# Reordering the fold products, their transfers and the last contraction in the tail of a ViT block

## The edit

On the DMA queue the read back of the up fold is issued before the down stores and not after them. On TensorE the fold of the up bias comes before the first output projection, one block of the high up fold before the second, and the second half of the down fold before the first hidden blocks. The wait for `oc_ready` moves from the down fold to the first contraction, since the down fold now uses other banks. The last four blocks of the contraction run by output chunk: all four for `ek` 0, then all four for `ek` 1. ScalarE drains the down fold before it loads the Gelu table. VectorE drains the first down tile after step 6 of the sine chain, where it was after step 7. The products themselves stay the same.

```diff
-    names += [(("oT", 0), 4), (("hbT", 1), 0), (("oT", 1), 5), (("ub",), 2), (("up", 0, 0), 3), (("bT",), 1)]
+    names += [(("oT", 0), 4), (("hbT", 1), 0), (("ub",), 2), (("oT", 1), 5), (("up", 0, 0), 3), (("bT",), 1)]
...
-    names += [(("m1", 0), 2), (("m1", 1), 4)] + [(("down", g), (6, 7, 5, 1)[g]) for g in range(DIAG)] + [(("rb2",), 3)]
-    names += [(("m1", m), (0, 5, 1, 2, 4, 3)[m - 2]) for m in range(2, NB)]
+    names += [(("down", g), (2, 4, 1, 5)[g]) for g in range(DIAG)] + [(("m1", 0), 3), (("m1", 1), 0), (("rb2",), 2)]
+    names += [(("m1", m), (4, 1, 5, 3, 0, 2)[m - 2]) for m in range(2, NB)]
...
+            sp.wait_ge(up_stored, 16 * 2)
+            for g in range(DIAG):
+                sp.dma_start(w_exp[g * SPAN:(g + 1) * SPAN, :, :].rearrange("p b e -> p (b e)"), up_rows[g])\
+                  .then_inc(loaded["up_back"], 16)
             for g in range(DIAG):
                 wait_drained(sp, "fold", 1, g)
             for g in range(DIAG):
                 sp.dma_start(down_rows[g], half_down[g * SPAN:(g + 1) * SPAN, :, :].rearrange("p b e -> p (b e)"))\
                   .then_inc(down_stored, 16)
-            sp.wait_ge(up_stored, 16 * 2)
-            for g in range(DIAG):
-                sp.dma_start(w_exp[g * SPAN:(g + 1) * SPAN, :, :].rearrange("p b e -> p (b e)"), up_rows[g])\
-                  .then_inc(loaded["up_back"], 16)
...
-            out_proj(0)
-            turn_out(1)
             pe.wait_ge(loaded["up_back"], 16 * DIAG)
             pe.wait_ge(diag_ready, DIAG)
             fold_up_bias()
+            out_proj(0)
+            turn_out(1)
+            fold_up_high(0, 0)
             out_proj(1)
-            fold_up_high(0, 0)
             turn_up_bias()
             fold_up_high(0, 1)
             fold_up_high(1, 0)
             fold_up_high(1, 1)
             spread_mean()
             turn_residual()
+            pe.wait_ge(loaded["down_back"], 16 * DIAG)
+            pe.wait_ge(grow_step["down_low"], HALF)
+            fold_down("down_low", [("down", g) for g in range(DIAG)])
...
             for m in range(2):
                 hidden(m)
-            pe.wait_ge(loaded["down_back"], 16 * DIAG)
-            pe.wait_ge(grow_step["down_low"], HALF)
-            pe.wait_ge(oc_ready, NT)
-            fold_down("down_low", [("down", g) for g in range(DIAG)])
             spread_rstd("rb2", 2)
             for m in (2, 3):
                 hidden(m)
-            for m in range(NB):
+            pe.wait_ge(oc_ready, NT)
+            for m in range(4):
                 if m % 2 == 0:
-                    for g in range(2) if m == 0 else (m // 2,):
-                        wait_drained(pe, "down", g)
-                contract(m)
-                if m + 4 < NB:
-                    hidden(m + 4)
+                    wait_drained(pe, "down", m // 2)
+                for ek in range(EC):
+                    contract(m, ek)
+                hidden(m + 4)
+            for c in (2, 3):
+                wait_drained(pe, "down", c)
+            for ek in range(EC):
+                for m in range(4, NB):
+                    contract(m, ek)
...
-            load_table(ACT.Gelu)
             for g in range(DIAG):
                 drain_down(g)
+            load_table(ACT.Gelu)
...
-                if c == 7:
+                if c == 6:
                     drain_down_high(0)
```

More of the change, by code:

```diff
@@ L647, in hidden, with contract @@
                 close_turn(ins, "m1", m)
-            def contract(m):
+            def contract(m, ek):
                 pe.wait_ge(gelu_done, m + 1)
[L651 to L655, removed]
+                ins = pe.matmul(y_tile(ek), w_down[:, m, ek * P:(ek + 1) * P], gT[:, m, :],
+                                start=(m == 0), stop=(m == NB - 1))
+                if m == NB - 1:
+                    ins.then_inc(y_ready, 1)
             def turn_residual():
```

## The computation

```python
h = patchify(x) @ W_proj.T + b_proj + pos_emb                  # 64 x 36 x 256
h = h + layernorm(attn(_layernorm(h)) @ Wo.T + bo) * gamma + beta
def ffn(x):
    h = x @ W_exp + b_exp                                      # 256 -> 1024
    h = butterfly(h, up_weights, 1024)                         # 10 stages of 2x2 mixes
    h = gelu(h + up_bias)                                      # exact gelu
    h = butterfly(h, down_weights, 1024)
    return h @ W_con + b_con + down_bias                       # 1024 -> 256
h = h + ffn(_layernorm(h))
```

## Where the time went without the edit

| | before |
|---|---|
| time, median of 2 runs | 95.57 us (95.42 to 95.73) |
| time of the profiled execution | 94.97 us |
| span of its slowest core (core 5) | 93.4 us |
| median span and mean granted TensorE clock, cores 0 to 3 | 85.9 us, 0.980 |
| the same, cores 4 to 7 | 93.2 us, 0.825 |
| core 5: TensorE matmul, VectorE, ScalarE, GpSimd busy | 84.4, 52.8, 44.8, 26.3 us |
| chain that ended last: share by engine | TensorE 75%, VectorE 7%, DMA 6% |

### Its profile

One profiled execution on the slowest core, in us unless ns is written; L12 is line 12 of the kernel. 1 busy time (PEld: TensorE's weight loads), 2 busy tenths in 40 slices (PEclk: granted clock), 3 DMA queues, 4 the chain that ended last, 5 costly groups with the idle time before them and its releaser, 6 DMA issues.

```text
span 93.4 us, 2591 instructions; the slowest of 8 cores (85.1 to 93.4 us)
## 1 busy us (share of the span) xinstructions
PE 84.4 (90%) x880; PEld 63.1 (68%) x880; DVE 52.8 (57%) x140; ACT 44.8 (48%) x98; POOL 26.3 (28%) x46
## 2 busy tenths in 40 slices
PE   2999997992999799999999997999979999999970
PEld 2985765762857476666878775689956777777730
DVE  4008845799592999899698057257680261111030
ACT  2309803617694976656795603105664772222200
POOL 6900000000485677875887100003003000000000
PEclk9999998888558888888888888888888888888886
DMA  1979999999200007986598989900100000000003
GB/s 16 256 196 291 300 321 311 313 299 353 74 7 4 0 7 158 70 147 81 110 211 221 222 209 207 176 15 1 2 1 0 7 0 0 0 0 0 0 0 126
DMA packets 6527, 11.01 MB, mean 118 GB/s; under 512 B 1716, under 2 KB 4980, under 8 KB 6004
## 3 DMA queue, kind: packets, MB, share of 16 engines
q1 hardware_dynamic: 6516, 10.86, 47.8%
HBM read 8.46 MB, written 2.40 MB: 116 GB/s over the span
## 4 chain that ended last, share of the span: by engine, by line
PE 75%; DVE 7%; DMA 6%; issue 4%; ACT 2%; SPq 1%; DVEq 0%; ACTq 0%
PE bank L502 16%; PE bank L645 10%; PE bank L652 10%; DMA front<-in_front 6%; PE bank L618 5%; PE bank L398 4%; PE bank L571 4%; PE bank L608 3%; PE bank L529 3%; PE bank L476 3%; PE bank L541 3%; PE bank L514 2%; PE bank L389 2%; DVE rb L1073 2%; PE bank L596 2%
## 5 line engine op out<-in xcount | busy, mean ns | idle before, releaser
L502 PE MATMUL bank<-front,alpha_diag 128*128 128x288 f32 (+1 forms) x60 | 15.8, 423 | 0.0
L502 PEld LDWEIGHTS bank<-front,alpha_diag 128*128 128x128 f32 x60 | 11.1, 222 | 3.4 <-issue 1.0
L645 PE MATMUL bank<-xnT,w_up 128*128 128x288 f32 x32 | 10.6, 473 | 0.7 <-DVE xnT L1122 0.7
L652 PE MATMUL bank<-gT,w_down 128*128 128x288 f32 x32 | 10.3, 469 | 0.0
L1161 DVE SCALAR_TENSOR_TENSOR front<-front,u 128x648 f32<-128x648 f32 x10 | 9.4, 938 | 0.8 <-POOL front L997 0.8
L997 POOL TENSOR_SCALAR front<-u 128x648 f32<-128x648 f32 x10 | 8.4, 843 | 4.8 <-DVE u L1173 2.7
L645 PEld LDWEIGHTS bank<-xnT,w_up 128*128 128x128 f32 x32 | 6.9, 222 | 2.9 <-issue 0.9
L652 PEld LDWEIGHTS bank<-gT,w_down 128*128 128x128 f32 x32 | 7.1, 222 | 2.3
L830 ACT ACTIVATE front<-front 128x648 f32<-128x648 f32 x10 | 7.3, 743 | 2.3 <-DVE front L1161 2.3
L1134 DVE TENSOR_TENSOR acc<-bank,rb 128x288 f32<-128x288 f32 x8 | 3.5, 455 | 8.4 <-PE bank L645 8.2
L892 ACT ACTIVATE gT<-acc,hid_bias 128x288 f32<-128x288 f32 x8 | 4.1, 531 | 7.9 <-DVE acc L1134 7.9
(11 more groups left out here) (130 smaller groups left out, 140.8 us busy)
## 6 DMA issues: line engine op xcount, KB each, us to landing
front<-in_front SPq DMA_DIRECT2D x6, 272.0 KB, 5.8
w_exp<-in_w_exp SPq DMA_DIRECT2D x1, 1028.0 KB, 12.1
up_scratch<-half_up SPq DMA_DIRECT2D x2, 514.0 KB, 7.8
w_exp<-up_scratch SPq DMA_DIRECT2D x4, 257.0 KB, 5.6
w_con<-in_w_con SPq DMA_DIRECT2D x1, 1024.0 KB, 15.2
down_scratch<-half_down SPq DMA_DIRECT2D x4, 256.0 KB, 4.0
w_con<-down_scratch SPq DMA_DIRECT2D x4, 256.0 KB, 8.3
w_attn<-in_wqk SPq DMA_DIRECT2D x1, 512.0 KB, 8.6
```

The source lines that it names most:

```text
L502: ins = pe.matmul(held[hg][PART_BANK[x]][:, PART_AT[x]:PART_AT[x] + width], alpha_diag[:, hg, x * NF + f, :], n[:, c % NBUF, x * MAIN:x * ...
L645: ins = pe.matmul(b[:, 0:TOKENS], w_up[:, k, m * P:(m + 1) * P], xnT1[:, k, :], start=(k == 0), stop=(k == EC - 1))
L652: ins = pe.matmul(y_tile(ek), w_down[:, m, ek * P:(ek + 1) * P], gT[:, m, :], start=(m == 0), stop=(m == NB - 1))
```

## Forecast, written ahead of the run

TensorE on the cores at the lower clock was taken as the limit. Two filled waits (-1.2 us), a new stall (+0.45) and an earlier addition (-0.25) summed to -1.0 us: 94.6 us, range 93.3 to 95.6 us.

## Measured

New time over old: 0.9876, so faster.

| | before | after |
|---|---|---|
| time, median | 95.53 us (94.56 to 95.93, 10 runs) | 94.34 us (93.65 to 94.64, 13 runs) |
| ratio to before | | 0.9876, 95% interval 0.9827 to 0.9925 |
| time of the profiled execution | 94.97 us | 93.86 us |
| span of its slowest core | 93.4 us (core 5, clock 0.825) | 92.3 us (core 4, clock 0.840) |
| TensorE busy on that core | 84.4 us | 84.2 us |

A forecast was written before the change was run, and what follows sets the result against it.

The forecast's parts named there:

- The main cause: Tail of core 5, at the lower clock: TensorE is the limit, and other work fills its only two waits.
- The term of 1.2 us for the two waits: Core 5's tail: up bias covers 0.5 us ahead of output projection, down fold 0.7 us ahead of first hidden block.
- The new stall of 0.45 us in the last contraction: Last contraction by chunks: block 7 could start about 86.5 us, its Gelu ends at 86.93; about 0.45 us lost.
- The gain of 0.25 us from the earlier first addition: End of last contraction: first chunk's sum no longer trails, only one addition follows the last matmul; about -0.25 us.
- The feared table load: Gelu table load, 1.28 us, between down drains and first Gelu: if drains end no earlier, all added, about 95.7 us.
- The read back ahead of the down stores doesn't by itself shorten the cores that end last: Earlier up read back helps core 0, which waits 1.6 us for it; core 5 has no such wait.
- the other die's waits shrink by up to 2.6 us more: Reason given for a 0.17 chance of over 2% faster, along with the clock perhaps being shared out differently.

The follow-up runs named there:

- the up part alone: Kernel before with up read back ahead of down stores, up bias ahead of first output projection, one high up block ahead of second; ratio 1.0011.
- the down part alone: Kernel before with down fold ahead of hidden blocks, centred-rows wait moved to the contraction, down drains ahead of Gelu table load; ratio 0.9913.

## Looking back

### Why the prediction was right, and where its steps missed

**Measured.** 94.34 us after 95.53 us, ratio 0.9876 (0.9827 to 0.9925). The forecast was 94.6 us, within 93.3 to 95.6 us, with no move of over 2% as the likeliest case (0.78).

**The main cause, right.** The cores that end last run at about 0.81 of TensorE's clock through the tail, and there TensorE had just two waits, 0.7 us ahead of the first hidden block and 0.5 us ahead of the output projection. The change moved products that had to be done anyway into them: the up bias into the second, the down fold into the first. On cores at the same clock the tail, from the first value product of the attention to the end of the span, shrank from 41.29 to 40.12 us. Of these 1.17 us, 0.95 us were idle time of TensorE and 0.22 us shorter busy time (37.16 to 36.94 us in the tail). With them the measured 1.2 us are all there.

**The term of 1.2 us for the two waits, right in sum and partly by luck.** By the first contraction 1.08 us were gained (24.06 less 22.98). The forecast had 0.5 us for the up part and 0.7 us for the down fold; they brought 0.75 and 0.33 us. A wait of 0.33 us was left ahead of the down fold, which the sum didn't have. The up part gained more than its wait: 0.57 us of idle time went, and TensorE's busy time there was 0.18 us shorter. The two misses nearly cancel.

**The new stall of 0.45 us in the last contraction, wrong.** The forecast took the 4.90 us of 16 matmuls as 0.31 us for each block's product and looked for block 7 at the fourth of them. A float32 product is two matmul instructions in this trace, so block 7 comes at the seventh: by the profile after, 84.61 + 6 x 0.306 = 86.45 us, and its Gelu ended at 85.98 us. There was no stall, and the stretch took 4.90 us again. The stall is real on cores at full clock, with 0.13 us: 4.17 us for the stretch by chunks, 4.04 us with the old order of blocks.

**The gain of 0.25 us from the earlier first addition, wrong.** The second addition waits for its own last product either way. On core 4 it started 5.08 us after the last stretch did, in both kernels. From that stretch to the end of the span 0.09 us were gained, no more than cores of one kernel differ. The two missed terms, +0.45 and -0.25, partly cancel as well, which is luck; together they are the difference between the forecast sum of 1.0 us and the measured 1.2 us.

**The feared table load, rightly left out of the sum.** Moved behind the down drains it ended at 72.88 us, and the first Gelu waited for VectorE until 74.22 us. The time that the forecast named for this case, about 95.7 us, doesn't follow from its own figures: 94.6 us and 1.28 us are 95.9 us.

**The read back ahead of the down stores doesn't by itself shorten the cores that end last, right as far as the traces show; that the other die's waits shrink by up to 2.6 us more, wrong.** The up read back is the transfer that brings the half-folded up weights back from DRAM for the up bias. None of the four cores at the lower clock waited for it before. It does have a part in the gain, which the forecast left out: on core 5 before it had landed by 57.2 us at the latest (last issue at 50.6 us, at most 6.6 us to landing), while the changed order wants it on core 4 at 56.94 us. On cores at full clock the wait for it, up to 1.6 us before, was to vanish. Instead TensorE now stood in a worse place, ahead of the first output projection, where it holds the whole attention chain: 0.9 to 1.9 us on three of the six such cores in the profile after, and on another chip a late projection on seven of eight, 6.2 to 7.6 us after the first value product, where it was 4.85 us. Most of that is not the read back itself: over these seven cores 4.4 us in all were for it and 8.0 us were a stop behind 12 of the 16 matmul instructions of the bias, whose cause is open. The down read back, now issued later and wanted sooner, became a wait of 0.8 to 1.4 us on three of the six such cores. On a chip where all cores ran near full clock the same change made the kernel slower, 1.0079 times before (1.0031 to 1.0126). On a second such chip the ratio was 1.0011 (0.9950 to 1.0072) with the up part alone and 0.9913 (0.9864 to 0.9961) with the down part alone: the down part gives at either clock, as far as its trace at full clock and the tail at 0.81 tell, while the 0.75 us of the up part are seen only on cores at 0.81, which had neither wait nor stop at the bias. With the read back put back behind the down stores TensorE waited 3.96 us for it, ratio 1.0381 (1.0267 to 1.0496).

**What is argued and not shown.** The split of the gain on cores at 0.81 is read from where in the tail the time went. Each part alone had one execution with two cores at about that clock (94.15 us with the up part, 95.52 us with the down part, against 95.00 and 95.72 us of the kernel before), too few to split the gain and without a trace. Neither the early read back nor VectorE's earlier drain of the first down tile was run alone. Whether the sign turns with the clock or with something else that differs between the chips is argued from the traces: on the first chip, too, the tails of cores near full clock took 35.7 to 37.3 us before and 36.1 to 38.9 us after. Why the first chip had cores at 0.81 and the other two hardly any is open.

### What to carry to other kernels

Filling a wait with work that is due anyway pays only if that work's own inputs are there when the wait begins; look at it on the cores that end last, and then on the fastest core, where the data is latest in relation to the engine. A product that waits for a transfer and stands ahead of a chain that doesn't need it holds that chain: with the bias put back behind the projection, the projection started up to 2.8 us sooner on cores at full clock, though whether the kernel as a whole gets faster stayed open (five runs, 88.47 to 91.72 us). And when counting along a row such as "x16", first find out how many instructions one product is.

### What was not expected of the hardware

- **A clock of 0.81 on pairs of cores.** On core 4 after it sets in at about 13 us and lasts to the last products. Cores at that level took 91 to 93 us of span in the changed kernel, the others 84 to 89 us. The Trainium skill, on the page "TensorE: Matmul & The Clock Gate", section "Seeing it yourself", tells of a peak-current limiter that holds a whole die at 13/16 of the clock, 81.2%. The level agrees with this case's 0.81; "whole die" doesn't: in the profile after, cores 4 and 5 had it and cores 6 and 7 of the same die were at 1.000, and there were executions with two, four, six and eight such cores.
- **The half clock as echo of a wait.** Cores at full clock fell to 0.50 (1.2 GHz) after waits of 1.5 to 4 us or after some stretches of part idleness, and stayed there for 3 to 6 us of dense work: the projection took 2.8 us for 1.5 us. It didn't follow each time: with 2.2 to 2.4 us of waiting at the bias, two cores of one execution fell and two kept 1.00. Core 4, at 0.81, didn't show it in the tail before or after, but that level doesn't exclude it: in the kernel before, core 5 went from 0.81 to 0.50 at about 24 us, after stretches in which TensorE was busy for 1.08 and 1.19 of 2 us each, and stayed there for some 3 us. The same page's section "HAM oscillation — how this bites in real kernels" tells of a clock that falls in a wait for data and makes the work behind it start cold; the trace of the changed kernel on another chip agrees in part, with 0.50 at 57 to 60 us on core 0 behind waits of 0.56 and 1.59 us, while core 2 with 0.34 and 1.86 us didn't fall.
- **A stop inside a group of products.** With the bias ahead of the projection, most cores at full clock stopped for 0.5 to 2.1 us after 12 of its 16 matmul instructions (6 of its 8 products), though the program has no wait between them. On core 0 of the changed kernel on another chip the data transfers had by then fallen from 328 GB/s (54 to 55 us) to 60 GB/s (55 to 56.5 us), and it went on at 56.42 us. With the bias behind the projection no core stopped inside the group, nor did any where the read back came late and TensorE waited 3.6 to 4.4 us ahead of the group. In core 0's gap from 55 to 56.5 us the trace has one transfer of instructions; whether the engine waited for its own code is not shown.
